# Router products issued behind the query product, in K's bank, and one expert-slot transpose moved ahead of an up product

**Profile.** One profiled execution on the slowest core, in us unless ns is written; L12 is line 12 of the kernel. 1 busy time (PEld: TensorE's weight loads), 2 busy tenths in 40 slices (PEclk: granted clock), 3 DMA queues, 4 the chain that ended last, 5 costly groups with the idle time before them and its releaser, 6 DMA issues. The chain is left out here.

```text
span 331.3 us, 8667 instructions
## 1 busy us (share of the span) xinstructions
PE 311.9 (94%) x3061; PEld 273.5 (83%) x3061; DVE 150.4 (45%) x334; ACT 135.7 (41%) x369; POOL 157.0 (47%) x397
## 2 busy tenths in 40 slices
PE   7899999999999999878998999999999999999990
PEld 6677778888887788658897999999999999999990
DVE  2657887778778888875641111121121112112200
ACT  2565555555555565443421323342222334222220
POOL 5788667667777756685347223322222321111111
PEclk9999999999999999999999999999999999999997
DMA  5992555455400110741467864555665554555000
GB/s 156 323 348 86 162 160 160 161 160 160 160 34 34 35 36 32 269 140 41 159 239 270 300 196 178 180 185 179 247 204 191 174 195 145 161 192 193 12 0 0
DMA packets 28696, 51.84 MB, mean 156 GB/s; under 512 B 3117, under 2 KB 18607, under 8 KB 28528
## 3 DMA queue, kind: packets, MB, share of 16 engines
q1 hardware_dynamic: 24720, 43.00, 38.0%
q0 software_dynamic: 2944, 8.13, 8.7%
q10 hardware_dynamic: 992, 0.17, 0.3%
HBM read 45.01 MB, written 7.21 MB: 158 GB/s over the span
## 5 line engine op out<-in xcount | busy, mean ns | idle before, releaser
L1104 PE MATMUL scores_all<-w_sb,hT 128*128 x368 | 83.0, 379 | 0.3 <-issue 0.3
L1104 PEld LDWEIGHTS scores_all<-w_sb,hT 128*128 128x128 f32 x368 | 68.3, 190 | 9.0 <-issue 0.6
L390 POOL DMA_INDIRECT out<-y_sb,scatter_i x23 | 23.1, 1006 | 107.9 <-DVE y_sb L824 101.7
L515 ACT ACTIVATE hT<-scores_all,b_sb 128x128 f32<-128x128 f32 x96 | 27.5, 368 | 53.8 <-PE scores_all L1089 53.2
L515 ACT ACTIVATE hT<-bank,b_sb 128x128 f32<-128x128 f32 x88 | 25.3, 368 | 54.7 <-PE bank L1089 54.4
L1089 PE MATMUL scores_all<-xeT,w_slot 128*128 128x128 f32 x384 | 45.3, 275 | 0.6 <-issue 0.6
L1089 PEld LDWEIGHTS scores_all<-xeT,w_slot 128*128 128x128 f32 x384 | 44.8, 192 | 1.3 <-issue 0.8
L1089 PE MATMUL bank<-xeT,w_slot 128*128 128x128 f32 x352 | 41.6, 276 | 1.0 <-issue 0.6
L1089 PEld LDWEIGHTS bank<-xeT,w_slot 128*128 128x128 f32 x352 | 41.0, 192 | 1.7 <-issue 1.2
L809 DVE COPY xeT<-bank 128x256 f32<-128x256 f32 x20 | 8.5, 425 | 66.6 <-PE bank L1075 66.6
L625 DVE TENSOR_REDUCE peaks<-scores_all 128x16 f32<-128x2048 f32 x16 | 36.6, 2291 | 0.4 <-PE scores_all L866 0.2
(11 more groups left out here) (155 smaller groups left out, 422.9 us busy)
## 6 DMA issues: line engine op xcount, KB each, us to landing
w_slot<-in_w SPq DMA_DIRECT2D x23, 1024.0 KB, 5.7
w_sb<-in_w SPq DMA_DIRECT2D x8, 1024.0 KB, 5.8
records<-record SPq DMA_DIRECT2D x16, 256.0 KB, 2.3
gathered<-in_x SPq DMA_DIRECT2D x3, 512.0 KB, 7.8
gathered<-in_ctxT SPq DMA_DIRECT2D x3, 512.0 KB, 7.5
b_sb<-in_b SPq DMA_DIRECT2D x1, 1024.0 KB, 10.6
gathered<-records,gather_i POOLq DMA_INDIRECT x23, 4.5
out<-y_sb,scatter_i POOLq DMA_INDIRECT x23, 2.4
```

The lines of the kernel that those rows point to most:

```text
L390: g.indirect_dma_start(out=out[:, :], out_offset=bass.IndirectOffsetOnAxis(ap=scatter_i[:, s:s + 1], axis=0), in_=y_sb[:, s % Y_RING], in_ ...
L515: ins = a.activation(hT[:, s % 2, c], H_BANK[s % 2][c // 4][:, P * (c % 4):P * (c % 4 + 1)], ACT.Gelu, bias=b1_sb[:, bass.ds(e * FC + c, 1)])
L1104: ins = t.matmul(Y_BANK[s % 2][:, 0:D], hT[:, s % 2, c], w2_flat[:, bass.ds(e * (FC * D) + c * D, D)], start=(c == 0), stop=(c == FC - 1))
```

**Starting point.**

| what | value |
|---|---|
| median of 3 runs | 333.46 us |
| profiled execution | 333.26 us, span 331.3 us |
| granted TensorE clock, mean | 0.994 |
| PE busy | 311.9 us (94% of the span) |
| PEld (weight load) busy | 273.5 us (83%) |
| DVE busy | 150.4 us (45%) |
| ACT busy | 135.7 us (41%) |
| POOL busy | 157.0 us (47%) |

**Task.**

```python
x = x + cross_attention(layernorm(x), ctx, ctx)   # 16 batches of 128 tokens, width 256, 16 heads of 16
u = layernorm(x)
expert_id = argmax(u @ wr + br)                   # the router: 8 experts, top 1
h = gelu(u @ w1[e] + b1[e])                       # 256 -> 1024
y = h @ w2[e] + b2[e]                             # 1024 -> 256
x = x + (y of each token's own expert)
```

**Patch.** The router product of batches 0 to 8 (LATE_ROUTES = 9) is no longer issued between the weighted values and the key product, but in the same round behind the query product, ahead of the turn of the normalized rows. It is written to columns 256 to 263 of K_BANK, not of V_BANK, and ScalarE copies these logits at the end of its round, not at its beginning. The waits follow. Batches 9 to 15 are routed as before. In the second part, the turn of the rows of slot 4 is issued ahead of the up product of slot 3, not behind it.

```diff
--- before.py
+++ after.py
@@ -178,6 +178,7 @@
         gathered_in = [sem(f"gathered_in{i}") for i in range(SLOTS)]
         y_out = [sem(f"y_out{i}") for i in range(Y_RING)]
 
+        LATE_ROUTES = FIRST - 1
         STAGES = ((0, FIRST, FIRST), (FIRST, NB, 13))
         RANKS, IDS = (V_BANK[:, D + P:], M_BANK), (V_BANK, M_BANK)
 
@@ -451,7 +452,7 @@
 
             def take_logits(b):
                 act.wait_ge(sm["logits_ready"], b + 1)
-                bank = (V_BANK if b < NB - 3 else K_BANK if b < NB - 1 else M_BANK)[:, D:D + E]
+                bank = (M_BANK if b == NB - 1 else V_BANK if LATE_ROUTES <= b < NB - 3 else K_BANK)[:, D:D + E]
                 a.copy(logits[:, b], bank).then_inc(sm["logits_taken"], 1)
 
             def take_k(b):
@@ -527,7 +528,7 @@
                 if b == FIRST + 5:
                     act.wait_ge(sm["ids_ready"], 1)
                     a.copy(ids[:, 0:EARLY], IDS[0][:, 0:EARLY]).then_inc(sm["ids_taken"], 1)
-                if live(b - 3):
+                if live(b - 3) and b - 3 >= LATE_ROUTES:
                     take_logits(b - 3)
                 if b == FIRST + 3:
                     act.wait_ge(sm["rank_ready"], 1)
@@ -545,6 +546,8 @@
                     take_x2T(b - 2)
                 if live(b + 3) and b > 0:
                     take_xT(b + 3)
+                if live(b - 3) and b - 3 < LATE_ROUTES:
+                    take_logits(b - 3)
 
             a.activation(warm[:], minus_half[:], ACT.Gelu)
             take_x2T(NB - 3)
@@ -904,6 +907,7 @@
                     pe.wait_ge(sm["wk_in"], 16)
                 pe.wait_ge(ctx_in[group_of[b]], 16)
                 wait_for(pe, "k_taken", b)
+                wait_for(pe, "logits_taken", min(b - 4, LATE_ROUTES))
                 for m in range(KC):
                     for c in range(KC):
                         ins = t.matmul(K_BANK[:, P * m:P * (m + 1)], wk_sb[:, c, P * m:P * (m + 1)], ctx_all[:, b, c],
@@ -922,7 +926,8 @@
                 if b == 0:
                     pe.wait_ge(sm["wv_in"], 16)
                 wait_for(pe, "q_taken", b + 1)
-                wait_for(pe, "logits_taken", b - 3)
+                if b - 4 >= LATE_ROUTES:
+                    wait_for(pe, "logits_taken", b - 3)
                 if b == FIRST + 4:
                     pe.wait_ge(sm["rank_saved"], 1)
                 for c in range(KC):
@@ -1049,6 +1054,8 @@
                     project_v(1)
                 if live(b + 2) and b > 0:
                     project_q(b + 2)
+                if live(b - 3) and b - 3 < LATE_ROUTES:
+                    route(b - 3)
                 if b == NB - 1:
                     keep_busy(4)
                 elif live(b - 2):
@@ -1135,8 +1142,8 @@
                 pe.wait_ge(sm["slots_done"], 2)
                 down(2, reg0)
                 turn_xe(3)
+                turn_xe(4)
                 up(3)
-                turn_xe(4)
                 for s in range(EARLY, SLOTS):
                     if s + 1 < SLOTS:
                         up(s + 1)
```

**Estimate beforehand.** The prediction took the attention rounds' first half as bound by VectorE, their second half and the expert stage by TensorE. It summed 333.46 + 4.0 (router products) - 0.5 (moved turn) = 336.9 us, between 335.2 and 338.2.

**Outcome.** Run time went up by 0.88%.

The changed kernel takes 336.97 us (median of 5 runs, 336.47 to 337.16); beside it the kernel before took 333.75 us (5 runs, 333.24 to 334.82). The ratio is 1.0088, with a 95% interval of 1.007 to 1.0106: slower by 2.9 us, between 2.3 and 3.5, and inside the predicted range.

What follows compares the result with a forecast made beforehand.

Steps and rivals of the forecast that it cites:

- The old place: Between weighted values and key product: removing the router product's 0.44 us leaves a hole, as the turn waits for VectorE's maxima; worth nothing.
- The new place: Behind the shifted scores: TensorE ends last, so the router product delays the next scores by about 0.44 us.
- hidden slack in this half of the round: Second half of a round: router product costs nothing, only the turn's gain stays, 332.7 us; chance of faster 0.10.
- The size per round: Rounds 3 to 11: each about 0.44 us longer, 9 x 0.44 = 4.0 us in all.
- The turn's gain: Slot 4 in the expert stage: 0.77 us wait goes, but gathered rows may not have landed; 0.5 us of gain.
- The sum: Whole kernel: 333.46 + 4.0 - 0.5 = 336.9 us.

**Why the prediction was right.**

**The main cause.** The changed kernel takes 336.97 us against 333.75 us because a router product costs nothing beside VectorE's maxima and 0.40 us a round in the half of the round where TensorE is what ends last (the busy half behind the shifted scores, up to the next scores). Nine rounds went from 8.46 to 8.87 us, 3.6 us in all. The moved turn of slot 4 gives back 0.8 us. Together that is 2.8 us; the timed ratio of 1.0088 is 2.9 us.

**The old place was free: shown.** The prediction said that a router product taken from beside VectorE's maxima leaves only a hole, as the maxima ended at 81.99 us and their turn started right behind them, at 82.05. With the nine products left out of the kernel before, the rounds stayed at 8.46 us, a hole of 0.51 us stood in front of the turned maxima, and the kernel took 334.19 us, a ratio of 1.001 (0.9997 to 1.0023). The product had filled 0.44 of these 0.51 us, so the old place was free but nearly full: some 0.07 us were left.

**The new place costs the product's time: shown.** The prediction said that TensorE, not ScalarE, ends last ahead of the next scores, so that a product put there delays them by its whole time. Behind the shifted scores TensorE waits for no other engine up to the next scores, which started 0.37 us after the exponentials they need. That distance is the sign to look for: had the scores started right behind the exponentials, the place would have had room. With the product there it grew to 0.77 us, by just the 0.40 us that the round grew. With the products alone at the new place and the turn as before, the kernel took 337.65 us against 333.81; with them left out of the changed kernel, bank, later copies and moved turn kept, 333.33 us and rounds of 8.46 to 8.48 us. So neither the bank, nor the new waits, nor ScalarE's later copy of the logits lengthens a round, and the prediction's rival, hidden slack in this half of the round, falls. In the profiled executions of both kernels without the products the first query product waited for its weights until 9.45 and 9.47 us, and not 8.5, so their whole times are a weaker measure than their rounds.

**The size per round was a little too high.** The prediction took 0.44 us, the product's share of the order at the old place, and so 4.0 us for nine. It measured 0.40 us: 0.37 us from its own start to the next product's, and 0.03 us more between the two turns behind it. That is 3.6 us. The Trainium skill, in TensorE: Matmul & The Clock Gate, section LDWEIGHTS, has a weight load's time go by its columns, P/1.2 ns; 128 columns give 107 ns, by an estimate from that page 0.43 us for the product's four loads. This agrees with the 0.44 us of the old place, and is somewhat above the 0.37 us of the new one. The eight result columns of the product don't make it cheap: its four loads took 0.40 us of the round, and the two loads of a turn with 128 result columns 0.22 us (77.95 to 78.17, in the changed kernel without the products), so about 0.1 us a load either way.

**The turn's gain was too low.** The prediction counted 0.5 us of gain for turning slot 4's rows ahead of slot 3's up product, for fear that slot 4's rows might not have landed. With the turn alone moved the kernel took 332.85 us against 333.81 us, and the way from slot 3's turn to slot 5's fell from 9.20 to 8.40 us, a gain of 0.80 us. The second turn waits for the copy of the first anyway, as the up product of slot 3 did before: the weight loads stood idle for 0.89 us there, and before for 0.84 us ahead of that up product. The rows landed within that wait, and the 0.77 us ahead of slot 4's up product went.

**The sum.** 4.0 - 0.5 = 3.5 us was predicted, 3.6 - 0.8 = 2.8 us is what the traces give, and the timed ratio says 2.3 to 3.5 us. Both errors point the same way. The predicted 336.9 us meets the 336.97 us as closely as it does partly by chance: it was added to a median of 333.46 us (333.46 + 3.96 - 0.5 = 336.92), and the same kernel beside the changed one took 333.75 us.

**The profiled execution overstates the loss.** Its span grew by 3.9 us, not 2.8. Besides the 3.6 us of the nine rounds and the 0.8 us given back, two stretches grew by 0.6 us each. One lies ahead of the nine rounds, most of it behind a hole of 0.29 us in the weight loads of round 1, after which the maxima were 0.47 us later. With the turn put back and the same attention code that step wasn't seen, so it isn't the change's. The other lies between the maxima of round 12 and slot 3's turn (63.10 us before, 63.69 after), where the wait for slot 3's gathered rows grew from 0.36 to 0.65 us. With the turn alone moved this stretch took 63.39 us, and with the router products alone moved 64.31 us. Whether the change has a part in it, one trace of each kernel doesn't say; the timed interval, up to 3.5 us, leaves at most 0.7 us for it.

**What to carry to other kernels.**

In a round where two engines take turns at being the one that ends last, an engine at 94% busy still has places where its work is free. Find, for each stretch, which of the inputs of the next step ends last, and measure by how much: an instruction under another engine's long operation costs nothing until the gap is full, and the same instruction beyond it costs its full time in every round. Before moving work, price both the place it leaves and the place it goes to; and put other work between a copy out of PSUM and the product that needs the copy. Here two turns in a row shared one such wait, and the second up product found its copy made.

**What the runs showed of the hardware beyond that.**

The busy time of VectorE fell by 2.7 us though it did the same work. The multiplication `weighed`, with two inputs in SBUF, took 0.91 us in one round of the kernel before, where GpSimd's add to `gathered` had started 0.09 us ahead of it. VectorE's line and GpSimd's, from the timeline of the kernel before:

```profile
75.79 0.72 POOL L335 TENSOR_TENSOR gathered<-gathered,bo_all 128x256 f32<-128x256 f32 x1
75.88 0.91 DVE L643 TENSOR_TENSOR weighed<-turned,recips 128x256 f32<-128x256 f32 x1
```

In the changed kernel the add ends at 77.97 us, before the multiplication starts:

```profile
77.24 0.73 POOL L336 TENSOR_TENSOR gathered<-gathered,bo_all 128x256 f32<-128x256 f32 x1
...
78.08 0.42 DVE L646 TENSOR_TENSOR weighed<-turned,recips 128x256 f32<-128x256 f32 x1
```

Over the rounds of the kernel before its time swung between 0.42 and 0.97 us, in the changed one it was 0.42 to 0.44 us in all rounds but two (0.57 and 0.53). In eight rounds of the kernel before the add had started first, and the multiplication ended 0.28 or 0.29 us after the add. Where the multiplication had started first, at 50.49 and 84.35 us, it took 0.43 and 0.42 us, and the add 0.89 and 0.95 us in place of 0.73. The Trainium skill, in SBUF — State Buffer, section Who interferes with whom, says that a VectorE instruction with two SBUF inputs contends with a GpSimd instruction that reads SBUF, since its second input comes through the shared read interface. This trace agrees: 0.91 us beside the add, 0.42 us clear of it. It gained no time here. In the kernel before the output product stands behind TensorE's turns in any case, and its rounds took 8.46 or 8.47 us with the multiplication at 0.42 us as with 0.97 us.
